# A Mamba-2, FFN and attention kernel: part of the dt chain and the addition of a group's scaled outputs move to GpSimd

## The diff under test

In the B/C stage 13 of the 19 steps of the dt chain move from VectorE to GpSimd, between its w_lo tiles. `yacc` gets a second buffer, by the parity of the group. For the seven evictions with k == 2, ScalarE writes the scaled bank into `part` (two buffers, in SBUF), behind its square of that step, and GpSimd adds `part` to `s_tok`, ahead of the w_lo tiles of that step. TensorE's first product of the next group waits for ScalarE's copy of its bank. The eviction with k == 10 stays on VectorE. In steps with k == 2 VectorE takes `decayed(o, i, 0)` after the first convolution tap, as in the others.

```diff
@@ bc_dve: what is left on VectorE
+        if i == 6:
+            dve.wait_ge(s.dt_pool, pooled + 5)
             dve.scalar_tensor_tensor(dt, z, 0.0, sp2, ALU.max, ALU.add).then_inc(s.dt_dve, 1)
...
         if i == 9:
-            dve.wait_ge(s.dt_act, acted + 6)
-            dve.tensor_scalar(den, th, -1.0, 1.0, ALU.mult, ALU.add).then_inc(s.dt_dve, 1)
-            dve.tensor_scalar(num, th, 1.0, None, ALU.add).then_inc(s.dt_dve, 1)
-            dve.wait_ge(s.dt_dve, done + 11)
+            dve.wait_ge(s.dt_pool, pooled + 6)
             dve.reciprocal(rd, den).then_inc(s.dt_dve, 1)
@@ bc_pool
-    for n in range(RING, N_BC + RING):
-        make_lo(pool, m, s, at, n)
+    def dt_step(i):
+        if i == 3:    # w = u + 1, d = w - 1, e = u - d
...
+        if i == 5:    # sp = e * rw, sp2 = sp + lw
...
+        if i == 8:    # den, num, near
...
+        if i == 10:   # q = num * rd, q - ex, q * near, eL = ex + q, memset of eL's first columns
...
+    for i in range(N_BC):
+        make_lo(pool, m, s, at, i + RING)
+        dt_step(i)
@@ scan_pe
             if o.evict:
-                pe.wait_ge(s.out_scaled, o.J * NC + (c + 2 - NC))
+                pe.wait_ge(s.part_ready, o.first_part + (c + 1))
@@ scan_act
+    def parts(o, c):
+
+        if c == 0:
+            act.wait_ge(s.rec_ready, o.done + 1)
+            act.wait_ge(s.w_used, o.at.tiles + (out_no(o) - 3 + 1 + RING))
+        if c >= 2:
+            act.wait_ge(s.out_scaled, o.J * NC + (1 - NC) + (c - 1))
+        act.activation(m.part[:, c % 2, :], m.ps[:, OB + c, :], ACT.Copy, scale=m.r4[:, c:c + 1]).then_inc(s.part_ready, 1)
...
         if o.old:
             square(o, i - 2)
+        if o.evict and o.k == 2:
+            for c in range(NC):
+                parts(o, c)
@@ scan_dve
         for c in range(NC):
-            if o.evict:
+            if o.evict and o.k == 10:
                 out_scaled(o, (c,))
             if o.new and c < 3:
                 conv(o, i, c)
-            if o.new and c == 0 and not o.evict:
+            if o.new and c == 0:
                 decayed(o, i, 0)
...
-            if o.evict:
-                decayed(o, i, 0)
@@ scan_pool
+    def add_part(o, c):
+
+        if c == 0:
+            pool.wait_ge(s.s_zeroed, b + 1)
+            pool.wait_ge(s.out_scaled, o.J * NC + (1 - NC))
+        pool.wait_ge(s.part_ready, o.first_part + (c + 1))
+        pool.tensor_tensor(m.s_tok[:, c, :], m.s_tok[:, c, :], m.part[:, c % 2, :], ALU.add).then_inc(s.out_scaled, 1)
...
         if o.old:
             sum_squares(o, i - 2)
+        if o.evict and o.k == 2:
+            for c in range(NC):
+                add_part(o, c)
         if o.new:
             make_lo(pool, m, s, o.at, hs_no(o) + RING)
```

More of the change, by code:

```diff
@@ L118, in place_memory @@
         m.dtt = sb("dtt", [P, NC, H], scope=scope)
-        m.yacc = sb("yacc", [P, T], scope=scope)
+        m.yacc = sb("yacc", [P, 2, T], scope=scope)
         m.s_tok = sb("s_tok", [P, NC, HID], scope=scope)
@@ L146, in place_memory @@
             m.ysq = sb("ysq", [P, 2, T], scope=inner)
+            m.part = sb("part", [P, 2, HID], scope=inner)
     sb2 = ctx.enter_context(ExitStack())
@@ L230, in place_semaphores @@
     s.dt_act = sem("dt_act")
+    s.dt_pool = sem("dt_pool")
     s.first_tap = sem("first_tap")
@@ L248, in place_semaphores @@
     s.scanned = sem("scanned")
+    s.part_ready = sem("part_ready")
     s.ce_ready = sem("ce_ready")
@@ L569 @@
 CONVS = N_BC + NJ * NT
-N_DT = 19
+N_DT = 6
+N_DT_POOL = 13
 N_DT_ACT = 9
@@ L671, in bc_pe @@
         if i == 8:
-            pe.wait_ge(s.dt_dve, b * N_DT + 8)
+            pe.wait_ge(s.dt_dve, b * N_DT + 3)
             for c in range(NC):
@@ L678, in bc_pe @@
             pe.wait_ge(s.dtt_ready, b + 1)
-            pe.wait_ge(s.dt_dve, b * N_DT + 9)
+            pe.wait_ge(s.dt_dve, b * N_DT + 4)
             for c in range(NC - 1):
@@ L708, in dt_step @@
         if i == 4:
-            act.wait_ge(s.dt_dve, done + 3)
+            act.wait_ge(s.dt_pool, b * N_DT_POOL + 1)
             act.activation(lw, w, ACT.Ln).then_inc(s.dt_act, 1)
@@ L713, in dt_step @@
         if i == 8:
-            act.wait_ge(s.dt_dve, done + 9)
+            act.wait_ge(s.dt_dve, done + 4)
             act.activation(ex, adt, ACT.Exp).then_inc(s.dt_act, 1)
             act.activation(th, adt, ACT.Tanh, scale=0.5).then_inc(s.dt_act, 1)
-            act.wait_ge(s.dt_dve, done + 10)
+            act.wait_ge(s.dt_dve, done + 5)
             act.activation(E, cs, ACT.Exp).then_inc(s.dt_act, 1)
@@ L731, in dt_step @@
         if i == 14:
-            act.wait_ge(s.dt_dve, (b + 1) * N_DT)
+            act.wait_ge(s.dt_pool, (b + 1) * N_DT_POOL)
             act.dma_start(m.step_decay.rearrange("n (r t) -> (n r) t", r=2), eL).then_inc(s.decay_stored, 16)
@@ L757, in bc_dve @@
     acted = number(dve, b * N_DT_ACT)
-    z, nab, u, w, lw, rw, d, e, sp, sp2, dt = (m.dtx[:, i, :] for i in (0, 1, 2, 3, 4, 9, 5, 6, 6, 7, 8))
-    adt, ex, th, cs, den, num, rd, q, near, eL = (m.dtx[:, i, :] for i in (1, 3, 2, 4, 7, 6, 0, 6, 9, 10))
+    pooled = number(dve, b * N_DT_POOL)
+    z, nab, sp2, dt, adt, cs, den, rd = (m.dtx[:, i, :] for i in (0, 1, 7, 8, 1, 4, 7, 0))
     def dt_step(i):
@@ L768, in dt_step @@
             dve.scalar_tensor_tensor(nab, z, -1.0, z, ALU.mult, ALU.min).then_inc(s.dt_dve, 1)
-        if i == 3:
-            dve.wait_ge(s.dt_act, acted + 2)
-            dve.tensor_scalar(w, u, 1.0, None, ALU.add).then_inc(s.dt_dve, 1)
+        if i == 6:
+            dve.wait_ge(s.dt_pool, pooled + 5)
+            dve.scalar_tensor_tensor(dt, z, 0.0, sp2, ALU.max, ALU.add).then_inc(s.dt_dve, 1)
             dve.wait_ge(s.dt_dve, done + 3)
[L773 to L786, removed]
             dve.wait_ge(s.dt_act, acted + 1)
@@ L789, in dt_step @@
         if i == 7:
-            dve.wait_ge(s.dt_dve, done + 9)
+            dve.wait_ge(s.dt_dve, done + 4)
             dve.tensor_tensor_scan(cs, m.in_chunk[:, :], adt, 0.0, ALU.mult, ALU.add).then_inc(s.dt_dve, 1)
         if i == 9:
-            dve.wait_ge(s.dt_act, acted + 6)
-            dve.tensor_scalar(den, th, -1.0, 1.0, ALU.mult, ALU.add).then_inc(s.dt_dve, 1)
-            dve.tensor_scalar(num, th, 1.0, None, ALU.add).then_inc(s.dt_dve, 1)
-            dve.wait_ge(s.dt_dve, done + 11)
+            dve.wait_ge(s.dt_pool, pooled + 6)
             dve.reciprocal(rd, den).then_inc(s.dt_dve, 1)
[L800 to L813, removed]
     for i in range(N_BC):
@@ L825, in bc_pool @@
     pool.memset(m.s_tok[:, :, :], 0.0).then_inc(s.s_zeroed, 1)
-    for n in range(RING, N_BC + RING):
-        make_lo(pool, m, s, at, n)
+    acted = number(pool, b * N_DT_ACT)
+    done = number(pool, b * N_DT)
+    pooled = number(pool, b * N_DT_POOL)
+    u, w, lw, rw, d, e, sp, sp2 = (m.dtx[:, i, :] for i in (2, 3, 4, 9, 5, 6, 6, 7))
+    adt, ex, th, den, num, rd, q, near, eL = (m.dtx[:, i, :] for i in (1, 3, 2, 7, 6, 0, 6, 9, 10))
+    def dt_step(i):
+        if i == 3:
+            pool.wait_ge(s.dt_act, acted + 2)
+            pool.tensor_scalar(w, u, 1.0, None, ALU.add).then_inc(s.dt_pool, 1)
+            pool.wait_ge(s.dt_pool, pooled + 1)
+            pool.tensor_scalar(d, w, 1.0, None, ALU.subtract).then_inc(s.dt_pool, 1)
+            pool.wait_ge(s.dt_pool, pooled + 2)
+            pool.tensor_tensor(e, u, d, ALU.subtract).then_inc(s.dt_pool, 1)
+        if i == 5:
+            pool.wait_ge(s.dt_pool, pooled + 3)
+            pool.wait_ge(s.dt_act, acted + 4)
+            pool.tensor_tensor(sp, e, rw, ALU.mult).then_inc(s.dt_pool, 1)
+            pool.wait_ge(s.dt_pool, pooled + 4)
+            pool.tensor_tensor(sp2, sp, lw, ALU.add).then_inc(s.dt_pool, 1)
+        if i == 8:
+            pool.wait_ge(s.dt_act, acted + 6)
+            pool.tensor_scalar(den, th, -1.0, 1.0, ALU.mult, ALU.add).then_inc(s.dt_pool, 1)
+            pool.tensor_scalar(num, th, 1.0, None, ALU.add).then_inc(s.dt_pool, 1)
+            pool.tensor_scalar(near, adt, -1.0, None, ALU.is_gt).then_inc(s.dt_pool, 1)
+        if i == 10:
+            pool.wait_ge(s.dt_pool, pooled + 8)
+            pool.wait_ge(s.dt_dve, done + 6)
+            pool.tensor_tensor(q, num, rd, ALU.mult).then_inc(s.dt_pool, 1)
+            pool.wait_ge(s.dt_pool, pooled + 9)
+            pool.tensor_tensor(q, q, ex, ALU.subtract).then_inc(s.dt_pool, 1)
+            pool.wait_ge(s.dt_pool, pooled + 10)
+            pool.tensor_tensor(q, q, near, ALU.mult).then_inc(s.dt_pool, 1)
+            pool.wait_ge(s.dt_pool, pooled + 11)
+            pool.tensor_tensor(eL, ex, q, ALU.add).then_inc(s.dt_pool, 1)
+            pool.wait_ge(s.dt_pool, pooled + 12)
+            pool.memset(eL.rearrange("p (c l) -> p c l", c=NC)[:, :, 0:1], 0.0).then_inc(s.dt_pool, 1)
+    for i in range(N_BC):
+        make_lo(pool, m, s, at, i + RING)
+        dt_step(i)
 LAST = NJ - 1
@@ L857, in __init__ @@
         self.done = self.J + (1 if k == 10 else 0)
+        self.first_part = (b * (NJ - 1) + j - 1) * NC
```

(11 more changed lines are left out.)

## The computation

```
proj = x @ in_proj_w.T                    # gate (8192), hBC (8192 + 2048), dt (128 heads)
hBC  = silu(causal_conv4(hBC))            # hs, B, C; 8 groups of B and C
dt   = softplus(dt + dt_bias)             # per token and head
A_dt = -exp(A_log) * dt
Y    = within-chunk part + carried-state part + D * hs        # chunks of 128 tokens
xg   = Y * silu(gate)
xr   = xg.reshape(b, L, 8, 1024)          # 8 groups of 1024 channels
xr   = xr * rsqrt(mean(xr * xr, -1) + EPS)
s    = (xr.reshape(b, L, 8192) * norm_weight) @ out_proj_w.T
```

## Baseline

| | |
|---|---|
| median of 3 runs | 2813.68 us (2813.61 to 2815.09) |
| profiled execution | 2815.46 us, its span 2813.1 us |
| PE busy | 2697.6 us, 96% |
| DVE busy | 1955.7 us, 70% |
| ACT busy | 1466.3 us, 52% |
| POOL busy | 1413.4 us, 50% |
| first B/C stage | about 30 to 112 us: PE 73.19 of 82, DVE 61.36, ACT 56.58, POOL 24.13 |
| first scan | about 112 to 934 us: PE 804.14 of 822, DVE 711.96, ACT 463.70, POOL 471.74 |
| chain that ended last | PE 81%, DVE 12%, ACT 4% |

### One profiled run, no edit

The page is one execution under the profiler, slowest core; times in us unless marked ns, Lnnn a source line. Parts: engine busy times, 40 slices in busy tenths (PEclk is TensorE's granted clock), DMA queues, the critical chain, the costliest instruction groups (busy, mean ns, idle before and its releaser), DMA issues.

```text
span 2813.1 us, 42722 instructions
## 1 busy us (share of the span) xinstructions
PE 2697.6 (96%) x15534; PEld 2155.6 (77%) x15534; DVE 1955.7 (70%) x2982; ACT 1466.3 (52%) x2999; POOL 1413.4 (50%) x1020
## 2 busy tenths in 40 slices
PE   6899999999999899999999999999999898999998
PEld 4788888888877678767877888888888786787687
DVE  5899999999982441154478999999999724422534
ACT  5555556555545442274375555555555454323733
POOL 2376666666650243354434666667666403433543
PEclk9999999999999999999999999999999999999999
DMA  3444444444434323213634444444444252222053
GB/s 101 131 147 147 146 147 163 151 150 147 147 115 121 92 83 83 79 50 101 191 90 144 146 153 152 150 146 154 147 147 147 98 153 78 83 79 83 2 174 129
DMA packets 163215, 347.90 MB, mean 124 GB/s; under 512 B 19649, under 2 KB 21441, under 8 KB 162497
## 3 DMA queue, kind: packets, MB, share of 16 engines
q1 hardware_dynamic: 156096, 334.57, 36.8%
q10 hardware_dynamic: 6912, 10.61, 1.1%
HBM read 342.09 MB, written 3.01 MB: 123 GB/s over the span
## 4 chain that ended last, share of the span: by engine, by line
PE 81%; DVE 12%; ACT 4%; issue 2%; POOL 0%; DMA 0%; ACTq 0%; DVEq 0%
PE ps L331 15%; PE ps L333 14%; PE ps L332 14%; PE ps L940 4%; PE ps L962 4%; PE ps L964 4%; PE ps L963 4%; PE ps L928 3%; PE ps L1337 3%; PE ps L1338 3%; PE ps L945 3%; PE ps L916 2%; DVE ps L1130 2%; PE ps L1651 2%; DVE s_tok L1184 2%
## 5 line engine op out<-in xcount | busy, mean ns | idle before, releaser
L400 POOL TENSOR_TENSOR w_lo<-raw,w_hi 128x512 fp32r<-128x512 f32 x576 | 846.3, 1477 | 718.2 <-ACT w_hi L393 717.8
L393 ACT ACTIVATE w_hi<-raw 128x512 fp32r<-128x512 f32 (+1 forms) x660 | 413.2, 627 | 539.0 <-PE ps L333 285.0
L331 PE MATMUL ps<-xl,w_hi 128*128 128x512 f32 x1472 | 600.4, 408 | 16.1 <-POOL w_lo L400 7.8
L333 PE MATMUL ps<-xh,w_hi 128*128 128x512 f32 x1472 | 580.2, 394 | 0.0
L332 PE MATMUL ps<-xh,w_lo 128*128 128x512 f32 x1472 | 578.7, 393 | 0.0
L1130 DVE TENSOR_TENSOR_SCAN ps<-eL,ident 128x512 f32<-128x512 f32 x256 | 461.0, 1801 | 0.5
L1043 ACT ACTIVATE Xd<-Xk,to_end 128x64 f32<-128x64 f32 x768 | 221.9, 338 | 353.0 <-DVE Xk L1122 353.0
L1242 POOL TENSOR_TENSOR yacc<-yacc,ysq 128x512 f32<-128x512 f32 x112 | 145.2, 1296 | 438.8 <-ACT ysq L1061 438.8
L331 PEld LDWEIGHTS ps<-xl,w_hi 128*128 128x128 f32 x1472 | 279.5, 190 | 80.4 <-DVE BT L590 10.2
L333 PEld LDWEIGHTS ps<-xh,w_hi 128*128 128x128 f32 x1472 | 279.3, 190 | 62.8
L332 PEld LDWEIGHTS ps<-xh,w_lo 128*128 128x128 f32 x1472 | 280.4, 190 | 57.2 <-issue 2.9
(11 more groups left out here) (238 smaller groups left out, 4923.1 us busy)
## 6 DMA issues: line engine op xcount, KB each, us to landing
raw<-in_wf SPq DMA_DIRECT2D x576, 256.0 KB, 4.1
eL<-step_decay SPq DMA_DIRECT2D x128, 512.0 KB, 4.1
eC<-chunk_decay SPq DMA_DIRECT2D x128, 384.0 KB, 4.6
raw<-in_wi SPq DMA_DIRECT2D x168, 256.0 KB, 2.7
q_scale<-in_q_scales SPq DMA_DIRECT2D x84, 256.0 KB, 3.4
xn<-in_x ACTq DMA_DIRECT2D x2, 1024.0 KB, 6.4
fx<-in_x ACTq DMA_DIRECT2D x2, 1024.0 KB, 4.9
out_x<-xo ACTq DMA_DIRECT2D x8, 256.0 KB, 2.5
```

Source lines behind the costliest of these rows:

```text
L331: pe.matmul(out, hi, xlo, start=first, stop=False)
L333: return pe.matmul(out, hi, xhi, start=False, stop=last)
L393: act.activation(m.w_hi[:, n % RING, :], src, ACT.Copy).then_inc(s.hi_ready, 1)
L400: pool.tensor_tensor(m.w_lo[:, n % RING, :], src, m.w_hi[:, n % RING, :].bitcast(F32), ALU.subtract).then_inc(s.lo_ready, 1)
```

## A guess before measuring

The prediction took TensorE to bound the kernel in the scan. It summed 2813.7 + 12 (boundaries) - 3 (B/C stages) to about 2822 us, with a range of 2794 to 2842 us.

## Measured

Run time went up by 0.75%.

The changed kernel takes 2835.02 us, the median of 6 runs (2833.81 to 2836.42), against 2815.19 us for the kernel before (6 runs, 2813.61 to 2817.35). The ratio is 1.0075, with a 95% interval of 1.0064 to 1.0086. The change makes the kernel slower by 20 us.

A forecast was written before the change was run, and what follows sets the result against it.

The forecast's parts named there:

- TensorE bounds the scan, and VectorE's lag at a boundary is all there is to win: In the scan, TensorE can gain only its 0.8 us idle at each of 14 boundaries, 11 us in all.
- The four additions take 5.2 to 6.9 us, ahead of the w_lo tiles: At the boundary, GpSimd's four additions take 1.30 to 1.7 us each and bring its need to 10.8 to 12.5 us.
- TensorE then waits 1 to 2 us, for w_lo or for the third and fourth copies: At each boundary, TensorE waits some 1 to 2 us for late w_lo, or copies whose buffers additions must free.
- The net loss is 0.7 to 1 us at a boundary, 10 to 14 us in all: At the scan's 14 boundaries, TensorE's new waits outweigh its gain by 0.7 to 1 us each, 10 to 14 us.
- The B/C stage gains 3 us for both sequences: In the B/C stages, ending TensorE's 3.0 us wait twice gives 6 us; GpSimd's thirteen more operations leave 3 us.
- The second accumulator frees nothing that was waited for: In the scan, a second buffer for yacc gains nothing, as nothing waited for it.
- The faster side, 2797 us, if the additions just fit: Additions fit GpSimd's 5.4 idle us; TensorE regains 11 us at boundaries, 6 us in B/C stages; chance of faster 0.33.
- The sum, 2822 us: Whole kernel: 2813.7 us, plus 12 us at the boundaries, less 3 us in the B/C stages.

## Afterwards

### Why the prediction was right in its direction and short in its size

The main cause of the measured outcome: GpSimd's four additions of 128x512 to `s_tok` run in one block of 5.98 us in the step with k == 2, ahead of the next w_lo tiles (the low parts of the weights), and TensorE waits for these at each of the 14 boundaries between groups. A boundary, this step and the one behind it, took 2.86 us more than two plain steps; with VectorE's four evictions it had been 1.13 us. The difference is 1.73 us, 24 us in all. With additions of one column in place of 512, and all else kept, the kernel took 2793.0 us, 42 us less than the changed kernel, and a boundary cost nothing. With the full additions spread one to a step it took 2801.1 us. With them in one block later in the same step it took 2846.2 us, of which some 14 us are a lower granted clock behind TensorE's longer wait.

Point by point:

- *TensorE bounds the scan, and VectorE's lag at a boundary is all there is to win.* Right. With the additions of one column, the two steps of a boundary take 11.22 and 11.23 us, as plain steps do, and TensorE is busy all through them. The term was undersized: the recorded idle time was 0.8 us, but the two steps were 1.13 us longer than plain ones, which makes 15.8 us and not 11 us in all. The dt chain alone and the kernel with additions of one column differ by about this: 2807.8 - 2793.0 = 14.8 us.
- *The four additions take 5.2 to 6.9 us, ahead of the w_lo tiles.* Right: 5.98 us. Three took 1.28 to 1.31 us; the third ran beside a scan instruction of VectorE and took 2.25 us.
- *TensorE then waits 1 to 2 us, for w_lo or for the third and fourth copies.* Right in kind, too small. It records 0.30 us for the fourth copy, 0.81 us and 0.99 us for two w_lo tiles, 2.10 us in all.
- *The net loss is 0.7 to 1 us at a boundary, 10 to 14 us in all.* This is the step that was mis-sized. The net is 2.86 - 1.13 = 1.73 us, 24 us in all. By the forecast's own terms, 1 to 2 us of waiting less the 0.8 us gained, it would have been 0.2 to 1.2 us; 0.7 to 1 us is narrower than these give. Waits and gains were both counted from recorded idle time, and the records catch 0.80 of 1.13 us before and 2.10 of 2.86 us after. What they leave out is no fixed share: 0.33 us for two waits, 0.76 us for three, and 0.24 us for the single wait of 2.53 us with the block later in the step (14.0 in place of 11.23 us at the higher clock), so 0.16 to 0.25 us for each wait. And the estimate of 1 to 2 us began from how full GpSimd is, not from when each w_lo is due.
- *The B/C stage gains 3 us for both sequences.* Right in sign, too small: the dt chain alone made the kernel 7.2 us faster. The forecast counted one wait of TensorE, 3.0 us for the masked products, which went; the waits named for w_lo also fell, from 2.6 to 1.1 us in the first stage, while others came. The granted clock rose with it: between 60 and 80 us it was 0.83 before and 1.00 in the changed kernel, and between 92 and 112 us it was 0.91 before. Between 92 and 107.6 us it was then 1.00. As an estimate from these averages, the lower clock took at most 0.17 x 20 + 0.09 x 20 = 5.2 us of the first stage before, and that stage got 4.9 us shorter. So the clock may make most of the gain; no run takes it and the shorter chain apart.
- *The second accumulator frees nothing that was waited for.* Nothing in the traces speaks against it: before, no listed wait of ScalarE at the boundary was for the mean square. It was not tried alone.
- *The faster side, 2797 us, if the additions just fit.* The kernel with one addition to a step came to 2801.1 us. The mechanism was real; the change as written did not have it.
- *The sum, 2822 us, against 2835.0 us.* That it is off by no more than 13 us is in part luck: the boundaries cost 12 us more than forecast, the B/C stages gained 4 us more, and these two misses offset each other in part. The rest, some 5 us, is the base, 1.5 us higher over all runs, and stages whose code is unchanged.

GpSimd also collides with VectorE's scan instruction. These rows of the changed kernel show it: VectorE's scan instructions, and GpSimd's work beside the one and the other:

```profile
219.03 1.32 DVE L1158 TENSOR_TENSOR_SCAN ps<-eL,ident 128x512 f32<-128x512 f32 x1
...
224.59 2.24 DVE L1158 TENSOR_TENSOR_SCAN ps<-eL,ident 128x512 f32<-128x512 f32 x1
```

```profile
219.20 2.25 POOL L1276 TENSOR_TENSOR s_tok<-s_tok,part 128x512 f32<-128x512 f32 x1
...
225.68 2.20 POOL L403 TENSOR_TENSOR w_lo<-raw,w_hi 128x512 fp32r<-128x512 f32 x1
```

The scan at 219.03 starts first and takes 1.32 us, and the addition that starts 0.17 us later takes 2.25 us in place of 1.3. The scan at 224.59 starts when GpSimd's Ce, from 223.88 to 225.73, is under way, and it is the scan that takes 2.24 us; the gate tile's w_lo, which starts during that scan, takes 2.20 us in its turn. The Trainium skill says so in "SBUF — State Buffer", section "Who interferes with whom": a VectorE instruction with two inputs in SBUF contends with a GpSimd instruction that reads SBUF, and "Issue order, not op shape, decides who blocks". The trace agrees, with about 1 us added to the later one.

The collisions weigh more than their share of the block. They stand at all 14 boundaries: the third addition takes 2.21 to 2.25 us and the gate tile's w_lo 2.18 to 2.21 us, some 0.9 us too long each. As an estimate from these rows, without the first the w_lo of hs would have been done at 222.99 us, when TensorE finishes its transposes, so the wait of 0.81 us would be gone, and without both most of the 0.99 us too. No run kept the block and took the collisions away, so how the 2.86 us divide between the block's length and the collisions is open. Two runs bear on it: in the kernel before, four extra additions that met no scan (a block of 5.03 us, begun 0.67 us earlier in the step) cost 0.14 us at a boundary, and the spread additions, which did meet scans but stood in idle time, cost 0.36 us. So neither has to be dear by itself; together, in front of w_lo, they cost 2.86 us.

### What to carry to other kernels

An engine with half its time idle can still be the wrong place for more work: lay its instructions out in order and compare each product's finish with the moment its reader wants it. Four additions of 1.3 us cost nothing measurable as single columns, 0.36 us of a group's period one to a step, and 2.86 us in a block; what counts is the longest stretch in front of a product with a deadline. Add to the block's length what it collides with: 5.03 us of additions without a collision were nearly free, 5.98 us with one were not. And when a bottleneck engine's loss is estimated from recorded idle time, compare whole steps, disturbed and undisturbed: here each wait cost 0.16 to 0.25 us more than the idle time recorded for it.

### What the runs showed of the hardware

- One wait of 2.53 us of TensorE was followed by a stretch at the lower granted clock (0.66 on average between 231 and 236 us, matmuls of 0.63 in place of 0.39 us) at 9 of 14 boundaries, 1.5 us each, and not at the other five. Two waits of 0.81 and 0.99 us, with 12 matmuls between, were followed by none at any of the 14. Here the four additions, moved so that their delay came in one wait instead of three, cost more for this reason.
- Additions of 128x512 fp32 from SBUF take 1.28 to 1.31 us on GpSimd alone, and 2.2 us where a VectorE scan instruction with two SBUF inputs had started first. Where the addition had started first, the scan took 2.19 us in place of 1.22. An addition of 128x1 shows 0.19 us.
- Four additions of the same size, as a block in the same place, cost a boundary 0.14 us in the kernel before, whose evictions stayed on VectorE, and the changed kernel's four cost it 2.86 us. In the first the wait of 0.64 us for w_lo took the place of one of 0.48 us for VectorE's lag. Its block was also 0.95 us shorter and began 0.67 us earlier in the step, so the lag is not shown to be the whole of it.
